# Order of the projection chunks, order of the first loads, and softmax row sums by a block of ones, in a transformer layer on eight cores

## The chip, the cores and the metric

The kernel runs on all 8 cores of one Trainium2 chip. Each core has its own copy of the program and its own inputs; there is no exchange between cores. The time is the device time of the slowest core, in microseconds (us).

## The reference

```python
x = x + layernorm(attention(layernorm(x)))        # 16 heads of 128, hidden size 2048
x = x + layernorm(ffn(layernorm(x)))
# attention, x of shape (2, 4096, 2048):
q = h @ wq.T + bq;  k = h @ wk.T + bk;  v = h @ wv.T + bv
attn = softmax(q @ k.T / sqrt(128)) @ v           # per head, over all 4096 keys of the sequence
out = attn @ wo.T + bo
# ffn, hidden size 8192:
hidden = silu(h @ W1.T) * (h @ W3.T)
out = hadamard_transform(hidden) @ W2.T
```

## The kernel before

A core owns 1024 of the 4096 tokens of one sequence, and computes keys and values of all 4096 for itself. The tokens come in four groups of 1024 (n = 0 to 3). The weights come in chunks of 512 output columns through two buffers `raw[0]` and `raw[1]`, and `CHUNKS` sets their order: in each group first the four chunks of keys, then the four of values. Every product is a one-level Strassen-like product (P1 to P7) whose sums of weight quarters (`Sw`) and of token quarters (`T`) VectorE makes; x tiles of the next group are normalised and transposed between the products. Then come 16 heads of attention, 32 steps each: scores, exp on ScalarE into four buffers `P`, values. VectorE adds the `P` tiles pairwise into two tiles `R` for the row sums, and into the steps of heads 0 to 13 a piece of the query and key projection of later heads is woven (banks 6 and 7 of PSUM). The row sums of a head are taken in the steps of the next one: 16 matmuls against a column of ones put them into `bank(7)` as 128 x 8, VectorE inverts them, and two transfers through the DRAM tensor `rsd` spread them over all partitions (`rinvb`). Output projection and feed-forward part follow.

Of the kernel before, what the change touches and what calls it, by code (L numbers as in the profile page):

```python
# [7 lines left out]
F32 = mybir.dt.float32  # L8
# [20 lines left out]
CHUNKS = ([(n, kind, i) for n in range(3) for kind in "kv" for i in range(4) if (n, kind, i) != (0, "v", 0)]  # L29
          + [(3, "v", i) for i in range(4)] + [(3, "qk", 0)])  # L30
# [41 lines left out]
def build_program():  # L72
# [18 lines left out]
    rsd = nc.dram_tensor("rsd", [NH, SP], F32).ap()  # L91
# [12 lines left out]
    sb_ones = nc.alloc_sbuf_tensor("sb_ones", [128, 2], BF16)  # L104
    sb_st = nc.alloc_sbuf_tensor("sb_st", [128, 64], F32)
    sb_rc = nc.alloc_sbuf_tensor("sb_rc", [128, 16], F32)
    sb_sh = nc.alloc_sbuf_tensor("sb_sh", [128, 8], F32)

    BASE = 17664
# [136 lines left out]
    with stack:  # L246
        s_const = sem("s_const")
# [9 lines left out]
        s_rawv = sem("s_rawv")  # L257
# [13 lines left out]
        s_rq = sem("s_rq")  # L271
# [12 lines left out]
        s_rst = sem("s_rst")  # L284
        s_rb = sem("s_rb")
# [75 lines left out]

        def raw_free(e, c):
            if c >= 2:
                chunk_done(e, c - 2)
                if ws_total[c - 2]:
                    e.wait_ge(s_ws[c % 2], ws_total[c - 2])

        def store_done(e, c):

            e.wait_ge(s_st[c % 2], 16 * (c // 2 + 1))  # L370
# [13 lines left out]
        with nc.Block() as block:  # L384

            @block.gpsimd
            def _(e):
                e.dma_start(out=raw[1][:, :], in_=wvb[0]).then_inc(s_rawv, 16)
                for c, (n, kind, i) in enumerate(CHUNKS):
                    if c == 0:  # L390
                        e.wait_ge(s_x[5], 16)
# [12 lines left out]
                    if c == POS[3]:  # L404
                        chunk_done(e, POS[3] - 1)
                        e.dma_start(out=qraw[0][:, :], in_=wqb[1]).then_inc(s_rq, 16)
                for b in range(2, NB, 2):
# [4 lines left out]
                    e.dma_start(out=qraw[1][:, :], in_=wqb[b // 2 + 1]).then_inc(s_rq, 16)  # L412
# [46 lines left out]
            def _(e):  # L459
                e.dma_start(out=sb_ident[:, :], in_=consts[:, 0:128]).then_inc(s_const, 16)  # L460
                e.dma_start(out=sb_h128[:, :], in_=consts[:, 128:256]).then_inc(s_const, 16)
                e.dma_start(out=sb_bcol[:, :], in_=bcols).then_inc(s_const, 16)
# [7 lines left out]
                for m in range(10):  # L470
                    load_x(m)
# [3 lines left out]

                norms = {1: [0], 2: [1], 3: [2], 4: [3, 4], 5: [5, 6], 6: [7]}
                for c, (n, kind, i) in enumerate(CHUNKS):
# [7 lines left out]
                    if n < 3:  # L485
                        for z in norms.get(c - POS[n] + 1, []):
                            m = 8 * (n + 1) + z
                            if m >= 10:
                                load_x(m)
# [10 lines left out]
                    if z < NC and not cast_load(z):  # L500
                        raw_free(e, z)
                        zn, zkind, zi = CHUNKS[z]
                        if zkind == "k":
# [6 lines left out]
                    if c == POS[3]:  # L510
                        store_done(e, POS[3] - 1)
                        store_done(e, POS[3] - 2)
                        for h in range(2):
                            e.dma_start(out=km[h][:, :], in_=kd[h]).then_inc(s_km[h], 16)

                store_done(e, NC - 3)
                store_done(e, NC - 2)
                e.wait_ge(s_stv, 16)
                for h in range(2):
                    e.dma_start(out=VB[h][:, :], in_=vd[h]).then_inc(s_vb[h], 16)  # L520
# [7 lines left out]

                def inverse(h):

                    e.wait_ge(s_rc, h + 1)
                    e.dma_start(out=rsd[h].rearrange("(p s) -> p s", s=8), in_=sb_rc[:, (h % 2) * 8:(h % 2) * 8 + 8]).then_inc(s_rst, 16)
                    e.wait_ge(s_rst, 16 * (h + 1))
                    if h > 0:
                        e.wait_ge(s_nrm, h)
                    e.dma_start(out=rinvb[:, :], in_=rsd[h:h + 1, :].partition_broadcast(128)).then_inc(s_rb, 16)

                load_k(1)
                for h in range(1, NH):
# [7 lines left out]
                    inverse(h - 1)  # L547
                inverse(NH - 1)
# [55 lines left out]
            def _(e):  # L604
# [14 lines left out]
                e.wait_ge(s_const, 16 * 3)  # L619

                def plain_values(m):
                    e.wait_ge(s_tev, 4 * (m + 1))
                    if m >= 4:
                        e.wait_ge(s_vpe, m - 3)
                    w = raw[1].ap().rearrange("p (f j n) -> p j f n", f=2, j=16)
                    for j in range(16):
                        last = e.matmul(bank(m % 4).rearrange("p (f n) -> p f n", f=2),  # L627
                                        XB[0][:, j * SP + m * 128:j * SP + (m + 1) * 128], w[:, j], start=(j == 0), stop=(j == 15))
                    last.then_inc(s_vp, 1)

                for m in range(8):
                    x_transposes(m)
                    if m == 1:
                        e.wait_ge(s_rawv, 16)
                    if m >= 1:
                        plain_values(m - 1)
                plain_values(7)
                for d, (c, part) in enumerate(DUOS):
# [46 lines left out]
                    k = d - FIRST[POS[n]] - 2  # L685
                    if n < 3 and 0 <= k < 8:
                        x_transposes(8 * (n + 1) + k)
                    e.wait_ge(s_S, 4 * c + 4)
                    for w in range(2):
                        e.wait_ge(s_cp, CP * d + 5 + w)  # L690
                        product("P3", w, 2 * w)
                    e.wait_ge(s_T, 4 * n + 4)
# [28 lines left out]
                def woven(b, t):  # L721

                    p, steps = WEAVE[t]
                    if steps[0] == 0:
                        if p == "P1":
                            if b % 2 == 0:
                                e.wait_ge(s_rq, 16 * (b // 2 + 1))
# [10 lines left out]
                        elif p == "P7":  # L738
                            e.wait_ge(s_bS, 4 * b + 3)
                            e.wait_ge(s_be, 3 * b + 1)  # L740
                            if b > 0:
                                e.wait_ge(s_rc, b)
# [19 lines left out]
                def row_sums(h):  # L762
                    e.wait_ge(s_tree, 14 * (h + 1))
# [4 lines left out]
                    if h >= 1:  # L768
                        e.wait_ge(s_rc, h)
                    f0 = 2 * (h % 2)  # L770
                    for f in range(2):
                        src = R[f0 + f].ap().rearrange("p (q s) -> p s q", s=8)
                        for s in range(8):
                            last = e.matmul(bank(7)[:, s:s + 1], src[:, s, :], sb_ones[:, 0:1],
                                            start=(f == 0 and s == 0), stop=(f == 1 and s == 7))
                    last.then_inc(s_rs, 1)
# [15 lines left out]
                for m in range(NH * TAU):  # L792
# [5 lines left out]
                    if t == 10 and h >= 1:  # L798
                        row_sums(h - 1)
# [15 lines left out]
                for i in range(8):  # L815
                    if i == 0:
                        e.wait_ge(s_nrm, NH - 1)
                        for c in range(4):
                            if c == 2:
                                row_sums(NH - 1)  # L820
# [7 lines left out]
                        e.wait_ge(s_rc, NH)  # L828
# [140 lines left out]
            def _(e):  # L969
# [14 lines left out]
                e.wait_ge(s_const, 16 * 3)  # L984
# [6 lines left out]
                for m in range(8):  # L991
                    root(m)
                    if m >= 2:
                        values_out(m - 2)
                    turned(m, XB[0], m, s_tp, s_tev)
                values_out(6)
                values_out(7)
                for d, (c, part) in enumerate(DUOS):
# [12 lines left out]
                    for w in range(2):  # L1011
                        keep(w, 1, 4, 2 * w)
                    for w in range(2):
                        keep(w, 2, 8, 2 * w)
                    k = d - FIRST[POS[n]]
                    if n < 3 and 1 <= k < 9:
                        root(8 * (n + 1) + k - 1)
                    if n < 3 and 2 <= k < 10:
                        if n >= 1 and k == 2:
                            e.wait_ge(s_mm, PM * FIRST[POS[n]])  # L1020
                        turned(8 * (n + 1) + k - 2, XB[(n + 1) % 2], k - 2, s_tp, s_tev)
# [4 lines left out]
                    for w in range(2):  # L1026
# [9 lines left out]
                        else:  # L1036
                            dst = (QT if w == 0 else K0)[0]
                            e.activation(dst[:, 512:1024], bank(2 * w), AF.Identity,
                                         bias=sb_bcol[:, 16 * w:16 * w + 1]).then_inc(s_cp, 1)

# [116 lines left out]
            def _(e):  # L1157
# [43 lines left out]
                def weight_sums(c):  # L1201
                    n, kind, i = CHUNKS[c]
                    z, nb = c % 2, 1 if kind == "v" else 2
# [3 lines left out]
                    a = raw[z].ap().rearrange("p (b q n) -> p b q n", b=nb, q=4)  # L1207
                    s = Sw[z].ap().rearrange("p (b q n) -> p b q n", b=nb, q=4)
                    e.tensor_tensor(s[:, :, 0, :], a[:, :, 2, :], a[:, :, 3, :], ALU.add).then_inc(s_S, 1)
                    e.wait_ge(s_S, 4 * c + 1)  # L1210
                    e.tensor_tensor(s[:, :, 1, :], s[:, :, 0, :], a[:, :, 0, :], ALU.subtract).then_inc(s_S, 1)
                    e.tensor_tensor(s[:, :, 2, :], a[:, :, 0, :], a[:, :, 2, :], ALU.subtract).then_inc(s_S, 1)
# [3 lines left out]
                def token_sums(xb, t, c0, n, s_sum, base):  # L1216

                    b3 = xb.ap().rearrange("p (j t) -> p j t", t=SP)
                    t3 = t.ap().rearrange("p (q j t) -> p q j t", q=3, t=512)
                    b11, b12 = b3[:, 0:8, c0:c0 + n], b3[:, 0:8, 512 + c0:512 + c0 + n]  # L1220
                    b21, b22 = b3[:, 8:16, c0:c0 + n], b3[:, 8:16, 512 + c0:512 + c0 + n]
                    t1, t2, t4 = (t3[:, q, :, c0:c0 + n] for q in range(3))
                    e.tensor_tensor(t1, b12, b11, ALU.subtract).then_inc(s_sum, 1)
                    e.wait_ge(s_sum, base + 1)
                    e.tensor_tensor(t2, b22, t1, ALU.subtract).then_inc(s_sum, 1)
# [404 lines left out]
```

## Time and profile before

| | |
|---|---|
| time, median of 3 runs | 2894.22 us (2884.94 to 2911.2) |
| the profiled execution, its own time | 2888.38 us |
| its span, slowest core | 2886.8 us |
| spans of the 8 cores | 2876.5 to 2886.8 us |
| TensorE busy | 2760.3 us (96%) |
| VectorE busy | 1682.6 us (58%) |
| ScalarE busy | 1092.5 us (38%) |
| share of L653 (projections), L717 and L787 (scores, values) in the chain that ended last | 20%, 6%, 6% |

Busy time is the time in which an engine executes instructions other than waits and register work. The chain that ended last is followed back from the last instruction to whatever released each step.

### The profile page before, as it was taken

Reading aid. Unit: us, or ns where it says so; the run is one execution under the profiler, and the core shown is the slowest. Engines: PE = TensorE matmul, PEld = TensorE weight load, DVE = VectorE, ACT = ScalarE, POOL = GpSimd, SP = SyncE. Lnnn points to the kernel's source line nnn. Section 1 sums busy time; section 2 is a strip of 40 time slices with the busy share of each in tenths; the row PEclk is TensorE's granted clock in tenths of the full one; section 3 lists DMA queues with packets and bytes.
Section 4 is the critical chain, followed back from the end, with each engine's and each line's share of the span. In section 5 each row is a group of like instructions: output and inputs, shape, how many; then the busy total and the mean of one; then the engine's idle time right before and its main releaser. Section 6 shows DMA issues by size and latency. Waiting matters only on the chain.

```text
span 2886.8 us, 45727 instructions; the slowest of 8 cores (2876.5 to 2886.8 us)
## 1 busy us (share of the span) xinstructions
PE 2760.3 (96%) x14944; PEld 1423.8 (49%) x14944; DVE 1682.6 (58%) x2449; ACT 1092.5 (38%) x1654; POOL 65.6 (2%) x125
## 2 busy tenths in 40 slices
PE   5989999998999999999999899999999999999997
PEld 2457486487844444444334444444444444444443
DVE  5555565564356666666657756665675767433444
ACT  3223232232268888888843322333333321000003
POOL 0000000000000000000000000000000000000000
PEclk9999999999999999999999999999999999999998
DMA  8885595543433443322354645586654664645357
GB/s 205 184 228 158 151 246 190 188 176 103 154 95 98 109 117 89 99 88 81 120 140 146 132 88 96 100 163 106 118 121 88 131 140 155 145 102 114 69 131 269
DMA packets 75378, 392.12 MB, mean 136 GB/s; under 512 B 9360, under 2 KB 9360, under 8 KB 50064
## 3 DMA queue, kind: packets, MB, share of 16 engines
q0 software_dynamic: 17936, 166.21, 30.8%
q1 hardware_dynamic: 57216, 223.00, 22.1%
q8 instruction: 130, 2.13, 0.3%
q14 instruction: 96, 0.79, 0.1%
HBM read 449.93 MB, written 96.53 MB: 189 GB/s over the span
## 4 chain that ended last, share of the span: by engine, by line
PE 85%; DVE 6%; issue 3%; DMA 3%; ACT 2%; DVEq 0%; ACTq 0%; SPq 0%; POOLq 0%
PE ps L849 26%; PE ps L653 20%; PE ps L924 15%; PE ps L717 6%; PE ps L787 6%; PE ps L756 5%; PE ps L811 4%; ACT P L1048 2%; PE ps L611 1%; DVE R L1347 1%; PE ps L859 1%; DMA wk_bf<-raw 1%; DMA raw<-wvb 1%; DMA xf<-x_all 1%; PE ps L627 1%
## 5 line engine op out<-in xcount | busy, mean ns | idle before, releaser
L1048 ACT ACTIVATE P<-ps 128x1024 bf16<-128x1024 f32 x512 | 520.1, 1026 | 107.4 <-PE ps L717 65.3
L849 PE MATMUL ps<-YB,uraw 128*128 128x512 bf16 x1488 | 331.3, 379 | 0.0
L787 PE MATMUL ps<-P,VB 128*128 128x512 bf16 x1024 | 305.3, 380 | 14.4 <-DVE Oun L1321 13.0
L1007 ACT COPY sc<-ps 128x256 f32<-128x256 f32 (+1 forms) x258 | 112.8, 437 | 511.5 <-PE ps L653 503.7
L1109 ACT COPY us<-ps 128x512 f32<-128x512 f32 x192 | 112.5, 587 | 447.3 <-PE ps L849 447.3
L1347 DVE TENSOR_TENSOR R<-P,P 128x1024 bf16<-128x1024 bf16 x256 | 176.6, 691 | 174.2 <-ACT P L1048 167.3
L1485 DVE TENSOR_TENSOR us<-ps,us 128x512 f32<-128x512 f32 x192 | 131.1, 690 | 211.0 <-ACT us L1109 113.1
L849 PE MATMUL ps<-YT,uS 128*128 128x512 bf16 x1024 | 234.2, 382 | 3.1 <-DVE YT L1405 3.1
L717 PE MATMUL ps<-QT,km 128*128 128x512 bf16 x768 | 229.1, 380 | 4.6 <-ACT P L1048 2.7
L849 PEld LDWEIGHTS ps<-YB,uraw 128*128 128x128 bf16 x1488 | 145.6, 98 | 175.6
L924 PE MATMUL ps<-comb,hs 128*128 128x512 bf16 x896 | 226.0, 383 | 1.3 <-ACT hs L1099 1.3
L924 PE MATMUL ps<-comb,hre 128*128 128x512 bf16 x896 | 208.6, 381 | 2.9 <-DVE comb L1511 2.9
L1256 DVE TENSOR_TENSOR stg<-ps,sc 128x256 bf16<-128x256 f32 x180 | 74.8, 423 | 193.9 <-ACT sc L1007 104.1
L1352 DVE TENSOR_TENSOR R<-R,R 128x1024 bf16<-128x1024 bf16 x224 | 155.0, 692 | 30.8 <-DVE R L1347 22.4
L787 PEld LDWEIGHTS ps<-P,VB 128*128 128x128 bf16 x1024 | 98.4, 98 | 136.3 <-issue 23.5
L849 PEld LDWEIGHTS ps<-YT,uS 128*128 128x128 bf16 x1024 | 100.8, 99 | 126.0 <-issue 7.0
L924 PEld LDWEIGHTS ps<-comb,hs 128*128 128x128 bf16 x896 | 88.3, 99 | 109.3 <-issue 5.5
L924 PEld LDWEIGHTS ps<-comb,hre 128*128 128x128 bf16 x896 | 87.9, 98 | 109.8 <-issue 5.2
L1141 ACT COPY dstg<-ps 128x512 f32<-128x512 f32 x24 | 14.1, 586 | 326.1 <-PE ps L924 310.7
L653 PE MATMUL ps<-raw,XB 128*128 128x256 bf16 x960 | 115.1, 277 | 23.3 <-DVE stg L1256 15.2
L717 PEld LDWEIGHTS ps<-QT,km 128*128 128x128 bf16 x768 | 72.5, 98 | 103.2 <-issue 22.3
L1267 DVE SCALAR_TENSOR_TENSOR stg<-ps,sb_bcol,sc 128x512 bf16<-128x512 f32 x72 | 52.8, 748 | 117.3 <-ACT sc L1007 81.2
(167 smaller groups left out, 3931.8 us busy)
## 6 DMA issues: line engine op xcount, KB each, us to landing
uraw<-w POOLq DMA_DIRECT2D x31, 2048.0 KB, 16.2
xf<-x_all SPq DMA_DIRECT2D x28, 1024.0 KB, 12.8
draw<-w2b POOLq DMA_DIRECT2D x13, 2048.0 KB, 13.6
raw<-wvb POOLq DMA_DIRECT2D x8, 2048.0 KB, 18.2
vd<-stg SPq DMA_DIRECT2D x16, 1024.0 KB, 5.7
raw<-wk_bf SPq DMA_DIRECT2D x8, 2048.0 KB, 11.0
raw<-wv_bf SPq DMA_DIRECT2D x8, 2048.0 KB, 10.8
VB<-vd SPq DMA_DIRECT2D x16, 1024.0 KB, 6.8
```

What stands on the lines that cost most here:

```text
L653: last = e.matmul(dst, left, right, start=(p in ("P1", "P2", "P7") and kj == 0), stop=(kj == 7), skip_group_check=p in JOINS)
L717: last = e.matmul(ps[m % 2][:, hh * 512:(hh + 1) * 512], left, QT[h % 4][:, hh * 512:(hh + 1) * 512], start=True, stop=True)
L756: last = e.matmul(dst, weight_part(p, rw, sw, kj, 128, 0), token_part(p, XB[1], T, kj, 0, 512), start=(p in ("P1", "P2", "P7") and kj == 0 ...
L787: last = e.matmul(bank(4 + hh), VB[h % 2][:, t * 128:(t + 1) * 128], P[m % 4][:, hh * 512:(hh + 1) * 512], start=(t == 0), stop=(t == TAU ...
L811: last = e.matmul(bank(c), attnT[:, k * SP + i * 128:k * SP + (i + 1) * 128], Wo[:, c * 8192 + k * 512:c * 8192 + (k + 1) * 512], start=(k ...
L849: last = e.matmul(bank(b), left, token_part(p, YB, YT, kj, 0, 512), start=(p in ("P1", "P2", "P7") and kj == 0), stop=(kj == 7), skip_grou ...
L924: return e.matmul(bank(r), hid_ap[tile][:, r * 128:(r + 1) * 128], comb[u][:, q * 2048 + j * 512:q * 2048 + (j + 1) * 512], start=first, s ...
L1007: e.copy(sc[which][j][:, 0:width], bank(b)[:, 0:width]).then_inc(s_cp, 1)
L1048: e.activation(P[m % 4][:, :], ps[m % 2][:, :], AF.Exp, bias=EXP_SHIFT, scale=EXP_SCALE).then_inc(s_exp, 1)
L1347: e.tensor_tensor(dst[:, :], P[m % 4][:, :], P[(m + 1) % 4][:, :], ALU.add).then_inc(s_pair, 1)
L1352: e.tensor_tensor(dst[:, :], dst[:, :], src[:, :], ALU.add).then_inc(s_tree, 1)
L1485: e.tensor_tensor(kept[:, :], bank(2 * which + 1), kept[:, :], ALU.add).then_inc(s_ua, 1)
```

## The change

Four things change at once. Keys and values take turns in a group of the projections, and in the last group the chunk of the first queries and keys comes ahead of the values. The first loads are ordered: two x tiles and half of the first value weights, then the rest; the plain value products are split into halves of columns to match. The sums of weights and of tokens are issued in pieces at other places, and two x tiles at a time are normalised and transposed within each chunk of keys. The row sums come from a matmul with a 128 x 128 block of ones, which leaves them on all partitions; the reciprocal is taken of 2 x 512 columns, straight into `rinvb`, and the DRAM tensor and its two transfers are gone. The two `R` tiles are added first, by one more addition per head.

```diff
-CHUNKS = ([(n, kind, i) for n in range(3) for kind in "kv" for i in range(4) if (n, kind, i) != (0, "v", 0)]
-          + [(3, "v", i) for i in range(4)] + [(3, "qk", 0)])
+CHUNKS = ([(n, kind, i) for n in range(3) for i in range(4) for kind in "kv" if (n, kind, i) != (0, "v", 0)]
+          + [(3, "qk", 0)] + [(3, "v", i) for i in range(4)])
...
-    sb_ones = nc.alloc_sbuf_tensor("sb_ones", [128, 2], BF16)
+    sb_ones = nc.alloc_sbuf_tensor("sb_ones", [128, 128], BF16)
...
-                e.dma_start(out=raw[1][:, :], in_=wvb[0]).then_inc(s_rawv, 16)
+                for f in range(2):
+                    if f == 1:
+                        e.wait_ge(s_x[3], 16)
+                    e.dma_start(out=raw[1][:, f * 4096:(f + 1) * 4096], in_=wvb[0, :, f * 4096:(f + 1) * 4096]).then_inc(s_rawv[f], 16)
...
                 for m in range(10):
+                    if m == 2:
+                        e.wait_ge(s_rawv[0], 16)
...
                     load_x(m)
...
-                def inverse(h):
-
-                    e.wait_ge(s_rc, h + 1)
-                    e.dma_start(out=rsd[h].rearrange("(p s) -> p s", s=8), in_=sb_rc[:, (h % 2) * 8:(h % 2) * 8 + 8]).then_inc(s_rst, 16)
-                    e.wait_ge(s_rst, 16 * (h + 1))
-                    if h > 0:
-                        e.wait_ge(s_nrm, h)
-                    e.dma_start(out=rinvb[:, :], in_=rsd[h:h + 1, :].partition_broadcast(128)).then_inc(s_rb, 16)
...
+                x_transposes(0)
+                for m in range(1, 5):
                     x_transposes(m)
-                    if m == 1:
-                        e.wait_ge(s_rawv, 16)
-                    if m >= 1:
-                        plain_values(m - 1)
-                plain_values(7)
+                    plain_values(m - 1, (0,))
+                plain_values(0, (1,))
+                plain_values(1, (1,))
+                x_transposes(5)
...
                             if b > 0:
-                                e.wait_ge(s_rc, b)
+                                e.wait_ge(s_rc, 2 * b)
...
-                def row_sums(h):
-                    e.wait_ge(s_tree, 14 * (h + 1))
+                def row_sums(h, half):
+
+                    e.wait_ge(s_tree, 15 * (h + 1))
                     if h + 1 < NB:
                         e.wait_ge(s_be, 3 * (h + 1) + 1)
                     else:
                         e.wait_ge(s_be, 3 * NB)
-                    if h >= 1:
-                        e.wait_ge(s_rc, h)
-                    f0 = 2 * (h % 2)
-                    for f in range(2):
-                        src = R[f0 + f].ap().rearrange("p (q s) -> p s q", s=8)
-                        for s in range(8):
-                            last = e.matmul(bank(7)[:, s:s + 1], src[:, s, :], sb_ones[:, 0:1],
-                                            start=(f == 0 and s == 0), stop=(f == 1 and s == 7))
-                    last.then_inc(s_rs, 1)
+                    if h < NH - 1 and h + half >= 1:
+                        e.wait_ge(s_rc, 2 * h + half)
+                    dst = bank(6 + half) if h == NH - 1 else bank(7)
+                    e.matmul(dst, sb_ones[:, :], R[2 * (h % 2)][:, half * 512:(half + 1) * 512],
+                             start=True, stop=True).then_inc(s_rs, 1)
...
-                    if t == 10 and h >= 1:
-                        row_sums(h - 1)
+                    if t in (9, 11) and h >= 1:
+                        row_sums(h - 1, int(t == 11))
...
+                    group_ends = n < 3 and d + 1 == FIRST[POS[n + 1]]
...
+                    ahead = d == LAST[c] and c + 1 < NC
+                    if ahead:
+                        first_weights(c + 1)
+                    if group_ends:
+                        e.wait_ge(s_tev, 32 * (n + 2))
+                        e.wait_ge(s_mm, PM * d + 10)
+                        token_sum(n + 1, 0)
                     for w in range(2):
                         total(w, 2, 12)
+                    if group_ends:
+                        token_sum(n + 1, 1)
+                        token_sum(n + 1, 2)
+                    if ahead:
+                        last_weights(c + 1)
...
-                def recip(h):
-                    e.wait_ge(s_rs, h + 1)
-                    if h >= 2:
-                        e.wait_ge(s_rst, 16 * (h - 1))
-                    e.reciprocal(sb_rc[:, (h % 2) * 8:(h % 2) * 8 + 8], bank(7)[:, 0:8]).then_inc(s_rc, 1)
+                def recip(h, half):
+                    e.wait_ge(s_rs, 2 * h + half + 1)
+                    src = bank(6 + half) if h == NH - 1 else bank(7)
+                    e.reciprocal(rinvb[:, half * 512:(half + 1) * 512], src).then_inc(s_rc, 1)
...
                         if i == 4 and h >= 1:
-                            recip(h - 1)
+                            recip(h - 1, 0)
+                            recip(h - 1, 1)
```

## Rows read from the trace of the kernel before

**Rows 1.** Stretches of core 1: length, busy us (instructions) of each engine, PEclk, DMA share, GB/s.
```profile
160.00:245.00 85.00, 73.56 (x619) 58.27 (x618) 44.54 (x71) 24.59 (x64) 1.07 (x2) 0.94 0.78 183
670.00:720.00 50.00, 43.02 (x375) 36.84 (x372) 25.05 (x31) 9.74 (x27) 0.53 (x1) 0.97 0.33 94
```

**Rows 2.** Timeline: the first matmuls, and around the row sums of one head.
```profile
30.68 1.86 PE L611 MATMUL ps<-sb_ident,xn 128*128 128x128 bf16 x16 [30.68 <-DVE xn L1198]
...
876.53 0.59 PE L756 MATMUL ps<-T,kS 128*128 128x512 bf16 x2
876.97 1.08 PE L774 MATMUL ps<-sb_ones,R 128*128 128x1 bf16 x16
```

**Rows 3.** Groups of VectorE by shape: count, busy us, mean ns, then idle before.
```profile
L1321 DVE COPY Oun<-ps 128x512 f32<-128x512 f32 x16 | 10.9, 684 | 0.0
L1177 DVE RECIPROCAL sb_st<-sb_st 128x1 f32<-128x1 f32 x56 | 8.9, 159 | 20.9 <-ACT sb_st L973 20.9
L1334 DVE RECIPROCAL sb_rc<-ps 128x8 f32<-128x8 f32 x16 | 3.3, 208 | 27.2 <-PE ps L774 27.2
```

More of the change, by code:

```diff
@@ L90, in build_program @@
     vd = nc.dram_tensor("vd", [NH, 128, SB], BF16).ap()
-    rsd = nc.dram_tensor("rsd", [NH, SP], F32).ap()
     yd = nc.dram_tensor("yd", [SP, D], F32).ap()
@@ L103, in build_program @@
     sb_bcol = nc.alloc_sbuf_tensor("sb_bcol", [128, 48], F32)
-    sb_ones = nc.alloc_sbuf_tensor("sb_ones", [128, 2], BF16)
+    sb_ones = nc.alloc_sbuf_tensor("sb_ones", [128, 128], BF16)
     sb_st = nc.alloc_sbuf_tensor("sb_st", [128, 64], F32)
-    sb_rc = nc.alloc_sbuf_tensor("sb_rc", [128, 16], F32)
     sb_sh = nc.alloc_sbuf_tensor("sb_sh", [128, 8], F32)
-    BASE = 17664
+    BASE = 17920
     def at(name, cols, dtype, off):
@@ L246, in build_program @@
     with stack:
+        s_id = sem("s_id")
         s_const = sem("s_const")
@@ L256, in build_program @@
         s_xn = sem("s_xn")
-        s_rawv = sem("s_rawv")
+        s_rawv = [sem(f"s_rawv{i}") for i in range(2)]
         s_vp = sem("s_vp")
@@ L270, in build_program @@
         s_vb = [sem(f"s_vb{i}") for i in range(2)]
-        s_rq = sem("s_rq")
+        s_rq = [sem(f"s_rq{i}") for i in range(2)]
         s_rk = sem("s_rk")
@@ L283, in build_program @@
         s_rc = sem("s_rc")
-        s_rst = sem("s_rst")
-        s_rb = sem("s_rb")
         s_oe = sem("s_oe")
@@ L360, in keeps, with left @@
             return (n == 0 and kind == "k") or (n == 1 and kind == "v")
+        def left(e, kind, i):
+            c = CHUNKS.index((0 if kind == "k" else 1, kind, i))
+            e.wait_ge(s_ws[c % 2], ws_total[c])
         def raw_free(e, c):
@@ L368, in store_done @@
         def store_done(e, c):
-            e.wait_ge(s_st[c % 2], 16 * (c // 2 + 1))
+            e.wait_ge(s_st[c % 2], 16 * sum(1 for z in range(c + 1) if z % 2 == c % 2 and CHUNKS[z][1] != "qk"))
         def up_weights(e, f):
@@ L387, in _ @@
             def _(e):
-                e.dma_start(out=raw[1][:, :], in_=wvb[0]).then_inc(s_rawv, 16)
+                for f in range(2):
+                    if f == 1:
+                        e.wait_ge(s_x[3], 16)
+                    e.dma_start(out=raw[1][:, f * 4096:(f + 1) * 4096], in_=wvb[0, :, f * 4096:(f + 1) * 4096]).then_inc(s_rawv[f], 16)
                 for c, (n, kind, i) in enumerate(CHUNKS):
                     if c == 0:
-                        e.wait_ge(s_x[5], 16)
+                        e.wait_ge(s_x[1], 16 * 2)
                     if c == 1:
@@ L405, in _ @@
                         chunk_done(e, POS[3] - 1)
-                        e.dma_start(out=qraw[0][:, :], in_=wqb[1]).then_inc(s_rq, 16)
+                        e.dma_start(out=qraw[0][:, :], in_=wqb[1]).then_inc(s_rq[0], 16)
                 for b in range(2, NB, 2):
@@ L411, in _ @@
                         e.wait_ge(s_pj, 7 * (b - 1))
-                    e.dma_start(out=qraw[1][:, :], in_=wqb[b // 2 + 1]).then_inc(s_rq, 16)
+                    e.dma_start(out=qraw[1][:, :], in_=wqb[b // 2 + 1]).then_inc(s_rq[b // 2 % 2], 16)
                     if b < 10:
@@ L459, in _ @@
             def _(e):
-                e.dma_start(out=sb_ident[:, :], in_=consts[:, 0:128]).then_inc(s_const, 16)
-                e.dma_start(out=sb_h128[:, :], in_=consts[:, 128:256]).then_inc(s_const, 16)
-                e.dma_start(out=sb_bcol[:, :], in_=bcols).then_inc(s_const, 16)
+                e.dma_start(out=sb_ident[:, :], in_=consts[:, 0:128]).then_inc(s_id, 16)
                 def load_x(m):
@@ L470, in _ @@
                 for m in range(10):
+                    if m == 2:
+                        e.wait_ge(s_rawv[0], 16)
+                    if m == 6:
+                        e.dma_start(out=sb_h128[:, :], in_=consts[:, 128:256]).then_inc(s_const, 16)
+                        e.dma_start(out=sb_bcol[:, :], in_=bcols).then_inc(s_const, 16)
                     load_x(m)
@@ L474, in _ @@
                             in_=stg[1].ap().rearrange("p (h k) -> p h k", h=4)).then_inc(s_stv, 16)
-                norms = {1: [0], 2: [1], 3: [2], 4: [3, 4], 5: [5, 6], 6: [7]}
                 for c, (n, kind, i) in enumerate(CHUNKS):
@@ L484, in _ @@
                             e.dma_start(out=wv_bf[i], in_=raw[c % 2][:, :]).then_inc(s_ws[c % 2], 16)
[L485 to L488, printed above, removed]
+                    if n < 3 and kind == "k":
+                        for m in (8 * (n + 1) + 2 * i + 2, 8 * (n + 1) + 2 * i + 3):
+                            if m < 32:
                                 load_x(m)
@@ L502, in _ @@
                         zn, zkind, zi = CHUNKS[z]
+                        left(e, "v" if zkind == "v" else "k", zi)
                         if zkind == "k":
@@ L514, in _ @@
                             e.dma_start(out=km[h][:, :], in_=kd[h]).then_inc(s_km[h], 16)
[L516 to L520, printed above, removed]
+                    if c == NC - 2:
+                        store_done(e, NC - 4)
+                        store_done(e, NC - 2)
+                        e.wait_ge(s_stv, 16)
+                        e.dma_start(out=VB[0][:, :], in_=vd[0]).then_inc(s_vb[0], 16)
+                store_done(e, NC - 1)
+                e.dma_start(out=VB[1][:, :], in_=vd[1]).then_inc(s_vb[1], 16)
                 def load_k(b):
@@ L546, in _ @@
                         load_k(h + 1)
-                    inverse(h - 1)
-                inverse(NH - 1)
                 for i in range(8):
@@ L617, in x_transposes, with plain_values @@
                     transposes(m, xn[m % 2], s_tp, s_tev)
[L619 to L631, printed above, removed]
-                    x_transposes(m)
-                    if m == 1:
-                        e.wait_ge(s_rawv, 16)
-                    if m >= 1:
-                        plain_values(m - 1)
-                plain_values(7)
+                e.wait_ge(s_id, 16)
+                def plain_values(m, halves):
+                    if halves[0] == 0:
+                        e.wait_ge(s_tev, 4 * (m + 1))
+                        if m >= 4:
+                            e.wait_ge(s_vpe, m - 3)
+                    w = raw[1].ap().rearrange("p (f j n) -> p f j n", f=2, j=16)
+                    for f in halves:
+                        e.wait_ge(s_rawv[f], 16)
+                        for j in range(16):
+                            last = e.matmul(bank(m % 4)[:, f * 256:(f + 1) * 256], XB[0][:, j * SP + m * 128:j * SP + (m + 1) * 128],
+                                            w[:, f, j], start=(j == 0), stop=(j == 15))
+                    if halves[-1] == 1:
+                        last.then_inc(s_vp, 1)
+                x_transposes(0)
+                for m in range(1, 5):
+                    x_transposes(m)
+                    plain_values(m - 1, (0,))
+                plain_values(0, (1,))
+                plain_values(1, (1,))
+                x_transposes(5)
+                plain_values(2, (1,))
+                plain_values(3, (1,))
+                plain_values(4, (0, 1))
+                x_transposes(6)
+                plain_values(5, (0, 1))
+                x_transposes(7)
+                plain_values(6, (0, 1))
+                plain_values(7, (0, 1))
+                e.wait_ge(s_const, 16 * 2)
                 for d, (c, part) in enumerate(DUOS):
@@ L684, in _ @@
                         product("P5", w, 2 * w)
-                    k = d - FIRST[POS[n]] - 2
-                    if n < 3 and 0 <= k < 8:
-                        x_transposes(8 * (n + 1) + k)
+                    if n < 3 and kind == "k":
+                        x_transposes(8 * (n + 1) + 2 * i)
                     e.wait_ge(s_S, 4 * c + 4)
@@ L691, in _ @@
                         product("P3", w, 2 * w)
+                    if n < 3 and kind == "k":
+                        x_transposes(8 * (n + 1) + 2 * i + 1)
                     e.wait_ge(s_T, 4 * n + 4)
@@ L726, in woven @@
                             if b % 2 == 0:
-                                e.wait_ge(s_rq, 16 * (b // 2 + 1))
+                                e.wait_ge(s_rq[b // 2 % 2], 16 * (b // 4 + 1))
                             else:
@@ L819, in _ @@
                             if c == 2:
-                                row_sums(NH - 1)
+                                e.wait_ge(s_rc, 2 * NH - 2)
+                                for half in range(2):
+                                    row_sums(NH - 1, half)
                             e.wait_ge(s_wo[c], 16 * 4)
@@ L827, in _ @@
                         e.wait_ge(s_oa, NH)
-                        e.wait_ge(s_rc, NH)
+                        e.wait_ge(s_rc, 2 * NH)
                     else:
@@ L983, in _ @@
                 e.wait_ge(s_memset, 4)
-                e.wait_ge(s_const, 16 * 3)
+                e.activation(sb_st[:, 63:64], sb_const[:, 0:1], AF.Sqrt, bias=EPS)
                 def values_out(m):
@@ L992, in _ @@
                     root(m)
-                    if m >= 2:
-                        values_out(m - 2)
+                    for z in {5: (0, 1), 6: (2, 3), 7: (4,)}.get(m, ()):
+                        values_out(z)
                     turned(m, XB[0], m, s_tp, s_tev)
-                values_out(6)
-                values_out(7)
+                for m in range(5, 8):
+                    values_out(m)
+                e.wait_ge(s_const, 16 * 2)
                 for d, (c, part) in enumerate(DUOS):
@@ L1012, in _ @@
                         keep(w, 1, 4, 2 * w)
+                    a = 8 * (n + 1) + 2 * i
+                    if n < 3 and kind == "k":
+                        root(a)
+                        root(a + 1)
                     for w in range(2):
                         keep(w, 2, 8, 2 * w)
[L1015 to L1019, printed above, removed]
+                    if n < 3 and kind == "k":
+                        if n >= 1 and i == 0:
                             e.wait_ge(s_mm, PM * FIRST[POS[n]])
-                        turned(8 * (n + 1) + k - 2, XB[(n + 1) % 2], k - 2, s_tp, s_tev)
+                        turned(a, XB[(n + 1) % 2], 2 * i, s_tp, s_tev)
                     if c >= 2 and kind != "qk" and d == FIRST[c]:
@@ L1039, in _ @@
                                          bias=sb_bcol[:, 16 * w:16 * w + 1]).then_inc(s_cp, 1)
+                    if n < 3 and kind == "k":
+                        turned(a + 1, XB[(n + 1) % 2], 2 * i + 1, s_tp, s_tev)
                 for m in range(NH * TAU):
@@ L1199, in x_norm, with weight_parts, first_weights @@
                                     ALU.subtract, ALU.mult).then_inc(s_xn, 1)
-                def weight_sums(c):
-                    n, kind, i = CHUNKS[c]
-                    z, nb = c % 2, 1 if kind == "v" else 2
+                def weight_parts(c):
+                    z, nb = c % 2, 1 if CHUNKS[c][1] == "v" else 2
+                    return (t[z].ap().rearrange("p (b q n) -> p b q n", b=nb, q=4) for t in (raw, Sw))
+                def first_weights(c):
                     if c >= 2:
@@ L1206, in weight_sums @@
                     raw_ready(e, c)
-                    a = raw[z].ap().rearrange("p (b q n) -> p b q n", b=nb, q=4)
-                    s = Sw[z].ap().rearrange("p (b q n) -> p b q n", b=nb, q=4)
+                    a, s = weight_parts(c)
                     e.tensor_tensor(s[:, :, 0, :], a[:, :, 2, :], a[:, :, 3, :], ALU.add).then_inc(s_S, 1)
@@ L1211, in weight_sums, with last_weights @@
                     e.tensor_tensor(s[:, :, 1, :], s[:, :, 0, :], a[:, :, 0, :], ALU.subtract).then_inc(s_S, 1)
+                def last_weights(c):
+                    a, s = weight_parts(c)
                     e.tensor_tensor(s[:, :, 2, :], a[:, :, 0, :], a[:, :, 2, :], ALU.subtract).then_inc(s_S, 1)
@@ L1214, in weight_sums, with token_sum @@
                     e.tensor_tensor(s[:, :, 3, :], a[:, :, 1, :], s[:, :, 1, :], ALU.subtract).then_inc(s_S, 1)
[L1216 to L1225, printed above, removed]
-                    e.tensor_tensor(b12, b22, b12, ALU.subtract).then_inc(s_sum, 1)
-                    e.wait_ge(s_sum, base + 2)
-                    e.tensor_tensor(t4, b21, t2, ALU.subtract).then_inc(s_sum, 1)
+                def token_sum(n, k):
+                    b3 = XB[n % 2].ap().rearrange("p (j t) -> p j t", t=SP)
+                    t3 = T.ap().rearrange("p (q j t) -> p q j t", q=3, t=512)
+                    b11, b12, b21, b22 = b3[:, 0:8, 0:512], b3[:, 0:8, 512:1024], b3[:, 8:16, 0:512], b3[:, 8:16, 512:1024]
+                    t1, t2, t4 = (t3[:, q, :, :] for q in range(3))
+                    if k == 0:
+                        e.tensor_tensor(t1, b12, b11, ALU.subtract).then_inc(s_T, 1)
+                    elif k == 1:
+                        e.wait_ge(s_T, 4 * n + 1)
+                        e.tensor_tensor(t2, b22, t1, ALU.subtract).then_inc(s_T, 1)
+                    elif k == 2:
+                        e.tensor_tensor(b12, b22, b12, ALU.subtract).then_inc(s_T, 1)
+                    else:
+                        e.wait_ge(s_T, 4 * n + 2)
+                        e.tensor_tensor(t4, b21, t2, ALU.subtract).then_inc(s_T, 1)
                 x_stats(0)
@@ L1234, in _ @@
                     x_norm(m)
-                weight_sums(0)
+                first_weights(0)
+                last_weights(0)
+                e.wait_ge(s_tev, 32)
+                token_sum(0, 0)
+                token_sum(0, 1)
+                e.wait_ge(s_vp, 8)
+                token_sum(0, 2)
+                token_sum(0, 3)
                 for d, (c, part) in enumerate(DUOS):
@@ L1238, in _ @@
                     width = 256 if kind == "v" else 512
-                    if c == POS[n] and d == FIRST[c]:
-                        e.wait_ge(s_tev, 32 * (n + 1))
-                        if n > 0:
-                            e.wait_ge(s_mm, PM * d)
-                        else:
-                            e.wait_ge(s_vp, 8)
-                        token_sums(XB[n % 2], T, 0, 512, s_T, 4 * n)
+                    group_ends = n < 3 and d + 1 == FIRST[POS[n + 1]]
                     def total(which, j, p):
@@ L1273, in _ @@
                     if d == 0:
-                        e.wait_ge(s_const, 16 * 3)
+                        e.wait_ge(s_const, 16 * 2)
                     for w in range(2):
                         total(w, 0, 2)
-                    k = d - FIRST[POS[n]]
-                    if n < 3 and 1 <= k < 9:
-                        x_stats(8 * (n + 1) + k - 1)
+                    if n > 0 and d == FIRST[POS[n]]:
+                        e.wait_ge(s_mm, PM * d)
+                        token_sum(n, 3)
+                    if n < 3 and kind == "k":
+                        m = 8 * (n + 1) + 2 * i
+                        x_stats(m)
+                        x_stats(m + 1)
+                        x_norm(m)
+                        x_norm(m + 1)
                     for w in range(2):
                         total(w, 1, 6)
-                    if n < 3 and 1 <= k < 9:
-                        x_norm(8 * (n + 1) + k - 1)
-                    if d == LAST[c] and c + 1 < NC:
-                        weight_sums(c + 1)
+                    ahead = d == LAST[c] and c + 1 < NC
[5 more added lines that the diff above has]
+                        token_sum(n + 1, 0)
                     for w in range(2):
                         total(w, 2, 12)
+                    if group_ends:
[3 more added lines that the diff above has]
+                        last_weights(c + 1)
                 def block_sums(b):
@@ L1292, in block_sums @@
                         rw, sw = qraw[min(b, 1)], qS[min(b, 1)]
-                        e.wait_ge(s_rq, 16 * (b // 2 + 1))
+                        e.wait_ge(s_rq[b // 2 % 2], 16 * (b // 4 + 1))
                     else:
@@ L1323, in normalise @@
                 def normalise(h):
-                    e.wait_ge(s_rb, 16 * (h + 1))
+                    e.wait_ge(s_rc, 2 * h + 2)
                     e.wait_ge(s_oe, h + 1)
@@ L1358, in _ @@
                         if i in (0, 8) and h >= 2:
-                            e.wait_ge(s_rs, h - 1)
+                            e.wait_ge(s_rs, 2 * (h - 1))
                         dst = {0: f, 1: ra, 2: ra, 3: rb, 4: ra, 5: rb, 6: rb, 7: rd}[i % 8]
@@ L1374, in _ @@
                             fold(f, ra)
+                            if i == 15:
+                                fold(f0, f1)
                         if i == 0 and 1 <= h <= NB:
@@ L1386, in _ @@
                             normalise(h - 1)
-                recip(NH - 1)
+                recip(NH - 1, 0)
+                recip(NH - 1, 1)
                 normalise(NH - 1)
```

## The prediction

> Where the change acts, the kernel is bound by TensorE in two ways. In the attention loop it runs almost without gaps, with ScalarE close behind and VectorE at 65%. In the projections it loses time to waits: 11.4 us idle and a granted clock of 0.94 between 160 and 245 us, 7.0 us idle between 670 and 720 us [rows 1].
>
> What should be gained. The waits of those two stretches go for the most part (token sums ahead of the group's end, the query chunk first, weight loads and stores no longer bunched): about 16 us. Loading x tiles 0 and 1 ahead of the others lets TensorE, whose first matmul starts at 30.68 us, start some 10 us earlier [rows 2], and the smaller gaps give about 4. In attention 16 matmuls of one column (1.08 us) become two of 512 columns, and since two such matmuls are spaced 0.43 us from the next there, this saves 0.5 us for each of 16 heads, 8 us [rows 2]. Together 38 us.
>
> What should be lost. The reciprocal now covers 2 x 512 columns in place of 8. One column takes 159 ns and eight take 208 ns, 7 ns for each further column, while a copy of 512 columns out of PSUM takes 684 ns, so that the source in PSUM doesn't explain the difference [rows 3]. My estimate for 512 columns is 159 + 511 x 7 = 3.7 us, twice a head. The second row-sum matmul and P7 of the woven product both write bank 7 and wait for a reciprocal; two steps of 1.3 us lie between the two sums, and one step before P7. So TensorE waits about 2.1 and 2.7 us: 13 heads x 4.8 plus 2 x 4 for the last heads, 70 us. At the end the two reciprocals (7.5 us) cost what VectorE now waits for rinvb through DRAM (7.3 us in the trace).
>
> Sum: 2894 - 38 + 70 = 2926 us.
>
> The strongest way to the other side is a reciprocal that takes one column a cycle like the copy (0.7 us): then nothing waits for it, the end saves 6 us too, and the time is about 2850 us.
>
> I predict 2926 us, range 2865 to 2960. Chances: faster by over 1% 0.20, within 1% 0.25, slower by over 1% 0.55.

## The result

The changed kernel is slower by one and a half per cent.

| | before | after |
|---|---|---|
| time, median | 2902.71 us (4 runs, lowest 2884.94) | 2939.14 us (4 runs, lowest 2935.46) |
| ratio after to before, 95% interval | | 1.0154 [1.011, 1.0198] |
| profiled execution, span of its slowest core | 2886.8 us | 2933.9 us |
| TensorE, VectorE, ScalarE busy | 96%, 58%, 38% | 94%, 61%, 37% |

The ratio leaves out one disturbed run of each kernel, of over 3200 us. The first matmul of each stage in the two profiles says where the time went. The stages are read off the first matmul on `km` (scores), on `Wo` (output projection) and on `uraw` (feed-forward).

| stage | before | after | difference |
|---|---|---|---|
| start to first score | 820.4 us | 790.2 us | -30.2 |
| attention, to first output-projection matmul | 657.4 us | 739.6 us | +82.2 |
| output projection | 160.8 us | 159.7 us | -1.1 |
| feed-forward, to the end | 1248.2 us | 1244.4 us | -3.8 |

The sum is +47.1 us, the difference of the spans. (The two slowest cores are 1 and 4; the -3.8 us is a difference between cores, as core 1 of the kernel after takes 1247.7 us there.) The projections gained and attention lost far more.

The two stretches of the projections that stood in [rows 1], in the kernel after (columns as there):

```profile
160.00:245.00 85.00, 84.74 (x620) 58.09 (x623) 45.91 (x70) 26.71 (x60) 1.27 (x2) 1.00 0.91 240
670.00:720.00 50.00, 49.89 (x361) 35.23 (x362) 27.96 (x33) 11.02 (x25) 0.00 (x0) 1.00 0.53 173
```

TensorE idles 0.3 us of the first where it idled 11.4, 0.1 us of the second where it idled 7.0, and the granted clock is 1.00 in both.

The groups of VectorE by shape, of the kernel after, with the two that answer to [rows 3]:

```profile
L1359 DVE COPY Oun<-ps 128x512 f32<-128x512 f32 x16 | 10.9, 684 | 0.0
...
L1371 DVE RECIPROCAL rinvb<-ps 128x512 f32<-128x512 f32 x32 | 107.3, 3355 | 14.4 <-PE ps L784 12.7
```

A reciprocal of 512 columns takes 3355 ns, five times the copy of that shape: 107.3 us of VectorE in place of 3.3. Who waited for whom, attention of the kernel after (total us, times, longest); neither of the first two has a counterpart in the kernel before:

```profile
PE ps L768 <- DVE rinvb L1371: 35.7, 13, 2.7
PE ps L784 <- DVE rinvb L1371: 19.7, 15, 3.1
...
PE ps L796 <- DVE Oun L1359: 13.8, 15, 1.6
```

L768 is the woven product, L784 the row sums. Around the row sums of one head, where [rows 2] had 16 short matmuls in 1.08 us and no wait, the timeline of the kernel after reads:

```profile
846.13 3.36 DVE L1371 RECIPROCAL rinvb<-ps 128x512 f32<-128x512 f32 x1
...
849.63 0.38 PE L784 MATMUL ps<-R,sb_ones 128*128 128x512 bf16 x1 [1.02 <-DVE rinvb L1371]
849.85 0.59 PE L796 MATMUL ps<-P,VB 128*128 128x512 bf16 x2
850.12 3.36 DVE L1371 RECIPROCAL rinvb<-ps 128x512 f32<-128x512 f32 x1 [0.63 <-PE ps L784]
...
853.62 0.59 PE L768 MATMUL ps<-XB,kS 128*128 128x512 bf16 x2 [2.75 <-DVE rinvb L1371]
...
854.81 1.06 PE L729 MATMUL ps<-QT,km 128*128 128x512 bf16 x2
...
857.89 0.59 PE L768 MATMUL ps<-T,kS 128*128 128x512 bf16 x2
```

The second row sum waits 1.02 us for the first reciprocal and P7 (the matmul of L768 at 853.62 us) 2.75 us for the second: both write bank 7. Then a pair of matmuls takes 1.06 us in place of 0.59. Stretches of the same core (columns as in [rows 1]) show the granted clock there:

```profile
849.00:851.00 2.00, 1.24 (x5) 0.48 (x5) 1.37 (x2) 0.41 (x1) 0.00 (x0) 1.00 0.00 0
851.00:853.60 2.60, 0.00 (x0) 0.01 (x1) 2.60 (x2) 1.50 (x2) 0.00 (x0) 1.00 0.00 0
853.60:855.50 1.90, 1.88 (x6) 0.76 (x7) 1.62 (x3) 0.00 (x0) 0.00 (x0) 0.64 0.00 0
855.50:857.30 1.80, 1.80 (x5) 0.60 (x4) 0.18 (x1) 1.02 (x1) 0.00 (x0) 0.50 0.00 0
857.30:859.00 1.70, 1.70 (x9) 0.77 (x8) 0.00 (x0) 0.74 (x1) 0.41 (x1) 0.93 0.00 0
```

After the wait TensorE works at half clock (0.50, 1.2 GHz) and returns to full. The whole of attention, first of the kernel before, then of the kernel after:

```profile
820.40:1477.80 657.40, 638.02 (x3073) 285.94 (x3074) 426.90 (x635) 548.80 (x584) 20.07 (x38) 1.00 0.36 100
790.20:1529.80 739.60, 654.62 (x2805) 278.84 (x2862) 531.77 (x665) 550.17 (x584) 20.15 (x38) 0.97 0.29 81
```

Over nearly all woven heads the period, from one head's first reciprocal to the next one's, is 47.65 us, where it was 41.86. One head of this core stands out: behind the same two waits (1.02 us at 1183.25, 2.75 us at 1187.23) the clock stayed at 1.00, and the next head began after 45.96 us. So the half clock costs 1.7 us a head.

### The profile page after: what moved, and what is told of

Same layout as the page of the kernel before. It is cut to its first block, busy times and chain, and to the rows that moved or that the text cites. A ratio compares the mean times of both kernels' runs of the same rounds, so it can differ in the third digit from the quotient of the medians.

```text
span 2933.9 us, 45369 instructions; the slowest of 8 cores (2926.3 to 2933.9 us)
## 1 busy us (share of the span) xinstructions
PE 2760.9 (94%) x14624; PEld 1428.5 (49%) x14848; DVE 1793.6 (61%) x2481; ACT 1099.1 (37%) x1655; POOL 65.8 (2%) x126
## 4 chain that ended last, share of the span: by engine, by line
PE 79%; DVE 10%; issue 5%; ACT 3%; DMA 3%; DVEq 0%; ACTq 0%; SPq 0%; another core or an unknown queue 0%; POOLq 0%
PE ps L860 26%; PE ps L664 22%; PE ps L935 14%; PE ps L729 4%; PE ps L796 4%; PE ps L820 4%; PE ps L768 3%; DVE rinvb L1371 3%; ACT P L1064 3%; DVE R L1384 2%; PE ps L608 1%; PE ps L870 1%; DVE R L1389 1%; DMA raw<-wkb 1%; DMA xf<-x_all 1%
## 5 line engine op out<-in xcount | busy, mean ns | idle before, releaser
L1389 DVE TENSOR_TENSOR R<-R,R 128x1024 bf16<-128x1024 bf16 x240 | 166.1, 692 | 32.4 <-DVE R L1384 22.5
L1540 DVE TENSOR_TENSOR comb<-draw 128x2048 bf16<-128x2048 bf16 x16 | 19.5, 1221 | 158.6 <-PE ps L935 151.8
L1371 DVE RECIPROCAL rinvb<-ps 128x512 f32<-128x512 f32 x32 | 107.3, 3355 | 14.4 <-PE ps L784 12.7
```

The lines of the kernel that those rows point to most:

```text
L1371: e.reciprocal(rinvb[:, half * 512:(half + 1) * 512], src).then_inc(s_rc, 1)
L1389: e.tensor_tensor(dst[:, :], dst[:, :], src[:, :], ALU.add).then_inc(s_tree, 1)
```

## The experiments

My theory was that the length of the wide reciprocal makes the loss, through bank 7. The rivals: the form of the new row sums (wide matmuls, one more addition, two waits on one bank), a late effect of the new order of chunks, and VectorE's time as such.

### A copy in place of the reciprocal

```diff
-                    e.reciprocal(rinvb[:, half * 512:(half + 1) * 512], src).then_inc(s_rc, 1)
+                    e.tensor_copy(rinvb[:, half * 512:(half + 1) * 512], src).then_inc(s_rc, 1)
```

> The kernel after, with each of the 32 wide reciprocals replaced by a copy of the same 128 x 512 tile; the division is left out, every wait and every other instruction stays. If it is the length of the reciprocal that costs (3.36 us each in the trace after, 0.68 us for a copy of that shape), the period of a woven head falls from 47.65 us to 41.3 to 41.9 us (before: 41.86), the granted clock in attention goes back to 1.00, and the kernel takes about 2850 us (2840 to 2860), ratio to before 0.98 to 0.985. If it is the form of the new row sums (two 512-column matmuls, both on bank 7, the extra addition per head, the waits between them), most of the 5.8 us per head stays: period over 45 us and time over 2900 us.

Measured: 2853.82 us, ratio to before 0.9867 [0.985, 0.9885], a little above the 0.98 to 0.985 that I gave. Its rows are of core 1, whose mean granted clock was 0.994; the slowest core had 0.98 here and 0.992 to 0.995 in the other runs of this kernel. Attention takes 658.3 us, at a granted clock of 1.00:

```profile
787.40:1445.70 658.30, 632.92 (x2862) 272.60 (x2863) 452.56 (x665) 550.07 (x584) 20.25 (x39) 1.00 0.34 91
```

Timeline of VectorE, the first copies of two heads in a row:

```profile
843.53 0.69 DVE L1371 COPY rinvb<-ps 128x512 f32<-128x512 f32 x1
...
885.64 0.69 DVE L1371 COPY rinvb<-ps 128x512 f32<-128x512 f32 x1
```

The period is 42.1 us, a little over the range I gave. The waits of that core in attention have one row for bank 7 after the copy, against 19.7 and 35.7 us in the kernel after:

```profile
PE ps L784 <- DVE rinvb L1371: 0.9, 2, 0.4
```

So the length of the reciprocals makes 739.6 - 658.3 = 81 us of the 82 us that attention lost (80 us with core 1 of the kernel after, whose attention took 738.2 us). The rest of the new form costs next to nothing, but saves nothing either: 658.3 us against 657.4 before.

### The row sums alone put back

```diff
-                    e.matmul(dst, sb_ones[:, :], R[2 * (h % 2)][:, half * 512:(half + 1) * 512],
-                             start=True, stop=True).then_inc(s_rs, 1)
+                    for f in range(2):
+                        src = R[f0 + f].ap().rearrange("p (q s) -> p s q", s=8)
+                        for s in range(8):
+                            last = e.matmul(bank(7)[:, s:s + 1], src[:, s, :], sb_ones[:, 0:1],
+                                            start=(f == 0 and s == 0), stop=(f == 1 and s == 7))
+                    last.then_inc(s_rs, 1)
...
-                    e.reciprocal(rinvb[:, half * 512:(half + 1) * 512], src).then_inc(s_rc, 1)
+                    e.reciprocal(sb_rc[:, (h % 2) * 8:(h % 2) * 8 + 8], bank(7)[:, 0:8]).then_inc(s_rc, 1)
```

with the two transfers through `rsd` and their waits as in the kernel before, and without the new addition of the two `R` tiles.

> The kernel after, with the row sums alone put back as they were: 16 one-column matmuls, reciprocal of 8 columns, two transfers through DRAM. The projections and first loads stay as changed. If the whole loss is in the row sums, attention takes 657 us again and the kernel 2939 - 82 = 2857 us, up to 2870 (ratio to before 0.985 to 0.99). If the new order of chunks and loads costs something in attention too (keys, values or weights that arrive late), attention stays over 665 us and the time over 2875 us.

Measured: 2857.23 us, ratio 0.9884 [0.9867, 0.9901], as the first theory had it. The first score comes at 791.3 us and attention takes 655.8 us. The new order of chunks and loads does no harm in attention; everything but the new row sums makes the kernel faster by 1.2%.

### The sums copied out of bank 7 first

```diff
-                    e.reciprocal(rinvb[:, half * 512:(half + 1) * 512], src).then_inc(s_rc, 1)
+                    dst = rinvb[:, half * 512:(half + 1) * 512]
+                    e.tensor_copy(dst, src).then_inc(s_rc, 1)
+                    e.wait_ge(s_rc, 2 * h + half + 1)
+                    e.reciprocal(dst, dst).then_inc(s_ri, 1)
```

> The kernel after, but VectorE first copies the 512 sums out of bank 7 (0.68 us), which frees the bank, and takes the reciprocal in place in SBUF behind it, so VectorE is busy longer, 8.1 us in place of 6.7 a head. If TensorE's waits for bank 7 (1.0 and 2.75 us a head) are all of the cost, they vanish and the time is about 2860 us, period under 42.5 us. If the block of VectorE time costs by itself, because the sums of P tiles behind it come late and exp has only four P buffers, exp waits for VectorE, TensorE for exp, and the period stays at 44 to 47 us, the time at 2890 to 2930 us. I expect the second, about 2895 us.

Measured: 2913.2 us, ratio 1.0076 [1.0059, 1.0094]; attention 710.7 us, period 45.0 us. The second theory holds in the main, and I put its cost too low by 18 us. The bank is free earlier, but P7 still waits 16.6 us in all for the second copy, which stands behind the first reciprocal. Most of the time only changes its place: attention is 52 us longer than with the copy alone, and TensorE waits 33.6 us for exp, where it waited 3.2. Waits in attention, slowest core:

```profile
ACT P L1065 <- DVE R L1388: 62.1, 32, 5.5
PE ps L730 <- ACT P L1065: 33.6, 20, 5.5
...
PE ps L769 <- DVE rinvb L1373: 16.6, 13, 1.3
```

and its timeline, behind the second reciprocal of a head:

```profile
896.94 3.35 DVE L1375 RECIPROCAL rinvb<-rinvb 128x512 f32<-128x512 f32 x1
...
900.21 0.63 DVE L1388 TENSOR_TENSOR R<-P,P 128x1024 bf16<-128x1024 bf16 x1
...
900.93 2.99 ACT L1065 ACTIVATE P<-ps 128x1024 bf16<-128x1024 f32 x3 [3.51 <-DVE R L1388]
...
902.10 0.59 PE L730 MATMUL ps<-QT,km 128*128 128x512 bf16 x2 [1.50 <-ACT P L1065]
```

The sum of two `P` tiles stands behind the reciprocals, exp has no free `P` buffer for 3.51 us, and TensorE waits 1.50 us for exp. The granted clock of attention is 0.99 here, against 0.97 in the kernel after. From SBUF the reciprocal takes 3353 ns, the same as from PSUM (3355).

## Why the prediction was right, and where its steps missed

I predicted 2926 us (2865 to 2960), slower, as the sum of 38 us gained and 70 us lost; measured were 2939 us. The main cause is the one I named: VectorE's reciprocal is slow for each column. With a copy of the same 128 x 512 tile in place of each of the 32 reciprocals (0.69 us against 3.36 us), which leaves the division out and changes nothing else, the kernel fell from 2939 to 2854 us and attention from 739.6 to 658.3 us, where the kernel before took 657.4 us. The total came out closer than its parts, and that was luck: the waits were put 15 us too high, and some 20 us of a lower clock were left out.

- **The length of the reciprocal, read from two short ones.** One column took 159 ns and eight 208 ns, and I made 3.7 us of 512, at 7 ns a column. It takes 3.355 us: (3355 - 159) / 511 = 6.25 ns a column. The rule held, the size was 10% high. That the source in PSUM plays no part is shown: with the sums copied to SBUF first and the reciprocal taken from there, it is 3353 ns.
- **The waits for bank 7, put at 2.1 and 2.7 us a head, 70 us in all.** The second row-sum matmul and P7, the woven product that also goes to bank 7, each wait for a reciprocal to have read the bank. In a woven head (one that has a piece of the query and key projection in its steps) they wait 1.02 and 2.75 us, and 19.7 + 35.7 = 55.4 us in all. The first was too high. The reciprocal is 0.35 us shorter, and 2.5 us of it run before the second row sum is due, where 2.1 us leave only 1.6 of my 3.7. That was a slip in my sum: I had put two steps of 1.3 us there, so that 3.7 - 2.6 = 1.1 us are left, or 1.4 with the 0.3 us that my other wait (2.7, for 3.7 - 1.3 = 2.4) had on top. It makes 13 x 0.7 = 9 of the 15 us.
- **The clock, which the sum left out.** Behind these waits TensorE runs at half clock. The granted clock of all of attention is 0.97 where it was 1.00; by that figure some 3% of 739.6 us, about 22 us, are lost (an estimate). With the waits of 55.4 us this gives 77 of the 81 us. One woven head of the same trace bears it out: it had the same waits of 1.02 and 2.75 us but kept the clock at 1.00, and took 45.96 us where the others took 47.65. That is 1.7 us a head, 20 us for the 12 others, and 45.96 is within 0.1 us of the 42.1 us with the copy plus the two waits. No run changed the clock alone.
- **8 us saved by two wide matmuls in place of 16 short ones.** None were saved. With the copy in place of the reciprocal a woven head takes 42.1 us, and 41.86 with the old row sums. The two new matmuls take TensorE 0.43 us, but the first waits 0.35 us on average for a VectorE result that the old place of the row sums left time for, and P7 waits a little behind the second.
- **10 us from the earlier start.** Only 0.5 us came. The first matmul starts at 23.3 us where it was 30.7, since the first x tile is there at 8.96 us instead of 22.7. But VectorE normalises a tile in about 4.8 us and waits again for later x tiles (2.35 and 2.88 us), and the clock is 0.91 from 40 to 60 us, where it was 1.00: the first product of the chunks starts at 73.1 us, where it was 73.6. How much each of these takes is not shown, as no run changed the loads alone.
- **20 us from fewer waits in the rest of the projections.** This stage gave 29.7 us (746.8 us before, 717.1 after). TensorE's listed waits in it fell from 33.9 us (6.1 of them for value weights, 4.0 for token sums, the rest for VectorE's evictions) to 9.4 us, and the clock rose from 0.99 to 1.00. So everything ahead of attention came out at my 30 us through two errors that cancel: luck.
- **The end of attention, put at no change.** The output projection is shorter by 1.1 us; with the copy in place of the reciprocal it was shorter by 5.3 us. The two last reciprocals take 6.57 us and stand in the open, and before VectorE waited 7.27 us there for the sums to come back through DRAM.

With the row sums alone put back as they were, the kernel took 2857 us, 1.2% faster than before (2890 us beside it): the change held a gain of about 33 us and a loss of about 82.

## What to carry to other kernels

The two transfers through DRAM of each head ran beside the matmuls, and in attention TensorE has no wait for them: with them attention took 655.8 us, with a copy in the place of the reciprocal, and no transfers, 658.3 us. The work that replaced them on VectorE cost 81 us. When an operation is widened to do away with a transfer, take its price per column from two narrow ones of the same kind, and not from a copy of the new shape. Then look at what stands behind it on its engine, at the bank that it holds, and at whether the clock falls behind the wait. Moving the wait off the bank was not enough here: with the sums copied out of bank 7 first, and the reciprocal taken from the copy, attention fell only from 739.6 to 710.7 us, about a third of the loss. P7 still waited 16.6 us for the second copy behind the first reciprocal, and the next work of VectorE, which releases the exp buffers, was late as well.

## What the runs showed of the hardware

- VectorE's reciprocal took 6.25 ns for each column of fp32 (159 ns for 1, 208 ns for 8, 3355 ns for 512), from PSUM and SBUF alike; a copy out of PSUM took 684 ns for 512. The Trainium skill, in VectorE: DVE Perf Modes, section Walkthrough: the 8-slice pipeline in each mode, describes the reciprocal as an iterated division with a repeat count of 8. Taken as eight cycles a column at the 0.96 GHz of that page's specifications, an estimate would be 8.3 ns a column and 4.3 us for 512. The trace has 6.0 cycles of 0.96 GHz, and decides.
- In the kernel after, behind waits of 1.02 and 2.75 us, 4 us apart, TensorE's granted clock went to 0.50 and was back some 4 us later, in 12 of the 13 woven heads of core 4 that hold row sums; in the thirteenth it stayed at 1.00 behind the same waits. Behind one wait of 3.12 us in each of the next two heads it fell too (0.83 over 10 us). In the kernel that copies the sums out of bank 7 before it takes the reciprocal, waits of 1.27 and 1.50 us, 5 us apart, left it at 1.00, and behind a wait of 5.48 us in a late head it was 0.50 for over 4 us. The Trainium skill, TensorE: Matmul & The Clock Gate, Part 1, says that the clock has two levels, half and full, that depend on how busy TensorE is; the rows with 0.50 and 1.00 agree.
